# Spreading queries and keys to head groups by 32-row matmuls in a 16-sequence, eight-block forward pass

## The edit

Queries and keys of a group's four heads now come out of the projection in neighbouring rows: the columns of the projection weights (and the biases of the cosine attention) are permuted on the host, before the launch. Group g then needs only rows 32g to 32g+31, so each of its two matmuls takes 32 rows of the table and 32 rows of the operand, and the four groups of one table are issued next to each other. A table shrinks from 128x512 to 128x128. The linear attention's state is masked by a table `own` that follows the new order of the keys' channels. The lists that weave the two fronts and the two backs are new on the three engines; those of the loop are the same.

```diff
-              ("den", HPG * P), ("dense", HPG * P), *((n, GROUPS * P) for n in SPLITS),
+              ("den", HPG * P), ("dense", HPG * P), *((n, P) for n in SPLITS), ("own", P),
...
 PE_RUNS = {
     "fronts": (
-        1, 1, 1, 1, 1, 1, 1, 1, 1, 1, 2, 2, 2, 1, 2, 2, 2, 1, 2, 1, 6, 2, 1, 1, 2, 1, 2, 1, 2, 1, 2, 1, 4, 2, 2,
...
+        1, 1, 1, 1, 1, 1, 1, 1, 1, 1, 2, 2, 2, 1, 2, 2, 5, 1, 5, 2, 1, 1, 2, 1, 4, 1, 2, 1, 2, 1, 2, 1, 3, 2, 2,
...
         def spread_pe(h, first, tables, done):


-            for g in range(GROUPS):
-                for i, table in enumerate(tables):
-                    last = nc.tensor.matmul(h.ps[:, g, :], picks[table][:, g * P:(g + 1) * P], halves_of(h, first + i),
-                                            start=(i == 0), stop=(i == 1))
-                if g % 2:
-                    last.then_inc(done.sem, 1)
+            for i, table in enumerate(tables):
+                for g in range(GROUPS):
+                    last = nc.tensor.matmul(h.ps[:, g, :], picks[table][rows(g, QUAD), :], halves_of(h, first + i)[rows(g, QUAD), :],
+                                            start=(i == 0), stop=(i == 1), skip_group_check=True)
+                    if i == 1 and g % 2:
+                        last.then_inc(done.sem, 1)
...
-            own = C("blk8").unsqueeze(1).broadcast_to([P, PAIR, P]).rearrange("p b (h d) -> p b h d", d=HD)
+            own = C("own").unsqueeze(1).broadcast_to([P, PAIR, P]).rearrange("p b (h d) -> p b h d", d=HD)
...
-    splits = {n: np.zeros((P, GROUPS, P), np.float32) for n in SPLITS}
+    splits = {n: np.zeros((P, P), np.float32) for n in SPLITS}
     for i in range(QUAD // HD):
         for n, mine in (("q_of_high", i < 2), ("q_of_low", i >= 2), ("k_of_high", i % 2 == 0), ("k_of_low", i % 2 == 1)):
-            splits[n][p, head % GROUPS, QUAD * (head // GROUPS) + HD * i + dim] = float(mine)
+            splits[n][p, QUAD * (head % HPG) + HD * i + dim] = float(mine)
...
+    grouped = np.arange(P).reshape(HPG, GROUPS, HD).transpose(1, 0, 2).ravel()
+
     def headed(q, k, v, o):
-        return {"q": q, "k": k, "v": v, "o": o}
+        return {"q": q[:, grouped], "k": k[:, grouped], "v": v, "o": o}
```

More of the change, by code:

```diff
@@ L492, in build @@
             first = cols["const"][2][n][0] - skip
-            picks[n] = nc.alloc_sbuf_tensor_at(f"picks_{n}", [P, HPG * P], F32R, offset=wts_base + 4 * first)
+            picks[n] = nc.alloc_sbuf_tensor_at(f"picks_{n}", [P, cols["const"][2][n][1]], F32R, offset=wts_base + 4 * first)
         weff = sb("weff", [P, 6 * P])
@@ L2023, in _constants @@
             "half": col(0.5), "one": col(1.0), "ln1024": col(np.log(1024.0)), "lin_eps": col(LIN_EPS), "den": den.reshape(P, -1), "dense": dense.reshape(P, -1),
-            **{n: t.reshape(P, -1) for n, t in splits.items()}}
+            "own": (GROUPS * (head[:, None] % HPG) + head[:, None] // HPG == head[None, :]).astype(np.float32), **splits}
 def _rows(v):
@@ L2073 @@
                 "down": _chunks(a["L2_ffn_down_w"].T[None])},
-        "arccos": {"q": qkv3[:, 0:P], "k": qkv3[:, P:2 * P], "v": qkv3[:, 2 * P:], "o": a["L3_attn_w_out"].T,
-                   "bq": b3[0:P, None], "bk": b3[P:2 * P, None], "bv": _rows(b3[2 * P:]), "bo": a["L3_attn_b_out"][:, None]},
+        "arccos": {**headed(qkv3[:, 0:P], qkv3[:, P:2 * P], qkv3[:, 2 * P:], a["L3_attn_w_out"].T),
+                   "bq": b3[0:P][grouped, None], "bk": b3[P:2 * P][grouped, None], "bv": _rows(b3[2 * P:]), "bo": a["L3_attn_b_out"][:, None]},
         "qlora": {"bias": a["L3_ffn_biases"].T, "gamma": a["L3_ffn_ln_gamma"].T, "beta": a["L3_ffn_ln_beta"].T},
```

## The computation

```python
h = NUM_HEADS                                   # 16, so dk = 8
Q = _split_heads(x @ WQ.T, h)
K = _split_heads(x @ WK.T, h)
V = _split_heads(x @ WV.T, h)
scores = jnp.einsum('bhqd,bhkd->bhqk', Q, K) / jnp.sqrt(jnp.float32(dk))
scores = jnp.where(causal, scores, NEG)
m = jnp.max(scores, axis=-1, keepdims=True)
e = jnp.exp(scores - m)
attn = e / jnp.sum(e, axis=-1, keepdims=True)
out = jnp.einsum('bhqk,bhkd->bhqd', attn, V)
...
```

## The kernel as it stood

| | before |
|---|---|
| time, median of 3 runs | 3529.91 us (3520.96 to 3533.36) |
| the profiled execution's own time | 3520.73 us |
| its span | 3518.9 us |
| mean granted TensorE clock | 0.799 |
| TensorE matmuls, busy | 2765.0 us (79%), 18736 instructions |
| TensorE weight loads, busy | 1622.9 us (46%) |
| VectorE, busy | 1817.1 us (52%) |
| ScalarE, busy | 1881.9 us (53%) |
| chain that ended last | PE 54%, ACT 20%, DVE 14%, issue 12% |

### One profiled run, no edit

How to read it: one execution, slowest core, us unless ns; L and a number is a source line. 1 busy time by engine, 2 the same in 40 slices (tenths; PEclk the granted TensorE clock), 3 DMA queues, 4 the chain that set the end, 5 groups by cost and what they waited for, 6 DMA issues and landing times.

```text
span 3518.9 us, 46207 instructions
## 1 busy us (share of the span) xinstructions
PE 2765.0 (79%) x18736; PEld 1622.9 (46%) x18736; DVE 1817.1 (52%) x2770; ACT 1881.9 (53%) x1764; POOL 3.6 (0%) x12
## 2 busy tenths in 40 slices
PE   7999898767987789877898678986789867897215
PEld 4766456343563445634456344553445534454102
DVE  5464655535555455554555445554465544664434
ACT  3433235764357633576335763457534575336994
POOL 0000000000000000000000000000000000000000
PEclk9997989668896688966889668886689866888557
DMA  3000000000000000000000000000000000000000
GB/s 129 1 1 1 19 1 1 1 1 7 1 1 1 1 7 1 1 1 1 7 1 1 1 1 7 1 1 1 1 4 1 1 1 1 4 1 1 0 0 6
DMA packets 4560, 19.38 MB, mean 6 GB/s; under 512 B 609, under 2 KB 865, under 8 KB 3809
## 3 DMA queue, kind: packets, MB, share of 16 engines
q1 hardware_dynamic: 4320, 16.10, 1.2%
HBM read 14.00 MB, written 2.10 MB: 5 GB/s over the span
## 4 chain that ended last, share of the span: by engine, by line
PE 54%; ACT 20%; DVE 14%; issue 12%; DMA 0%; DVEq 0%; ACTq 0%; SPq 0%
ACT back_cosines L1318 7%; PE one_ps L1707 3%; ACT back_cosines L1320 3%; PE two_ps L683 3%; PE one_ps L860 2%; PE two_ps L1273 2%; PE one_ps L683 2%; PE two_ps L555 2%; DVE back_nsum L1328 2%; PE one_ps L835 2%; PE two_ps L908 2%; PE one_ps L841 2%; PE two_ps L999 1%; ACT front_scratch L931 1%; PE two_ps L860 1%
## 5 line engine op out<-in xcount | busy, mean ns | idle before, releaser
L1318 ACT ACTIVATE back_cosines<-back_cosines 128x4096 f32<-128x4096 f32 x128 | 458.0, 3610 | 0.5
L931 ACT ACTIVATE front_scratch<-one_ps 128x1152 f32<-128x1152 f32 x168 | 171.7, 1022 | 267.5 <-PE one_ps L846 267.3
L1328 DVE TENSOR_REDUCE back_nsum<-back_cosines 128x8 f32<-128x2048 f32 x64 | 143.1, 2279 | 246.5 <-ACT back_cosines L1318 246.5
L1320 ACT ACTIVATE back_cosines<-back_cosines,wts 128x4096 f32<-128x4096 f32 x64 | 236.6, 3700 | 5.0 <-DVE back_cosines L1391 4.7
L795 DVE TENSOR_REDUCE front_negm<-one_ps 128x8 f32<-128x1024 f32 (+1 forms) x168 | 203.7, 1220 | 41.0 <-PE one_ps L770 40.0
L835 PE MATMUL one_ps<-ident_bf,mask_q 128*128 128x256 bf16 x480 | 95.1, 307 | 91.4 <-ACT front_scratch L931 79.4
L1707 PE MATMUL one_ps<-front_xn,wts 128*128 128x512 f32 x252 | 139.8, 683 | 31.4 <-DVE front_scratch L1738 31.4
L1273 PE MATMUL two_ps<-back_cosines,back_vs 128*18 128x256 f32 x896 | 91.9, 559 | 70.1 <-DVE back_vs L1340 70.1
L1391 DVE TENSOR_SCALAR back_cosines<-two_ps 128x2048 f32<-128x2048 f32 x56 | 128.3, 2290 | 32.3 <-PE two_ps L1255 32.2
L694 ACT ACTIVATE back_cosines<-two_ps,wts 128x512 fp32r<-128x512 f32 x28 | 19.3, 688 | 230.1 <-PE two_ps L908 230.1
L764 PE MATMUL one_ps<-front_qkr 32*128 32x128 f32 (+1 forms) x896 | 127.3, 390 | 17.9 <-issue 10.3
(11 more groups left out here) (624 smaller groups left out, 6151.4 us busy)
## 6 DMA issues: line engine op xcount, KB each, us to landing
wts<-w_dram SPq DMA_DIRECT2D x1, 4184.0 KB, 18.0
front_xin<-x_dram SPq DMA_DIRECT2D x8, 256.0 KB, 4.4
out_dram<-back_z SPq DMA_DIRECT2D x8, 256.0 KB, 2.0
wts<-w_dram SPq DMA_DIRECT2D x1, 1903.0 KB, 7.1
wts<-w_dram SPq DMA_DIRECT2D x1, 1736.5 KB, 21.8
wts<-w_dram SPq DMA_DIRECT2D x1, 1152.0 KB, 16.6
wts<-w_dram SPq DMA_DIRECT2D x3, 256.0 KB, 8.5
wts<-w_dram SPq DMA_DIRECT2D x1, 516.5 KB, 4.9
```

Of the source, the lines that this page charges most:

```text
L931: nc.scalar.activation(h.probs[:, e % 2, 0:n * HEADW].rearrange("p (k c) -> p k c", c=HEADW), h.ps[:, 0:n, 0:HEADW], ACT.Exp, scale=float( ...
L1318: nc.scalar.activation(cosines, cosines, func, scale=scale).then_inc(h.arc_pass.sem, 1)
L1320: nc.scalar.activation(cosines, cosines, func, scale=scale, bias=C(bias)).then_inc(h.arc_pass.sem, 1)
L1328: nc.vector.tensor_reduce(h.nsum[:, kt, :].rearrange("p (g2 j) -> p j g2", g2=2), h.cosines[:, u % 2, kt * 4 * TOK:(kt + 1) * 4 * TOK].rea ...
```

## Timing with the edit

The edit saved 1.7% of the run time.

| | before | after |
|---|---|---|
| time, median of 4 runs | 3530.12 us (3520.96 to 3533.36) | 3468.01 us (3455.28 to 3481.44) |
| ratio, 95% interval | | 0.9834 (0.9806 to 0.9862) |
| the profiled execution's own time | 3520.73 us | 3460.64 us |
| its span | 3518.9 us | 3458.9 us |
| mean granted TensorE clock | 0.799 | 0.783 |

The account below looks back on a forecast made before the run. TensorE was taken as busiest, with more than half of the chain that ended last. Shorter spread blocks, 60 us after a third off 85, and 3 us of constants, orders -10 to +10, summed to about 65 us: 3465 us, 3415 to 3515.

Parts of the forecast that it names:

- The block's length: Spread of queries and keys on TensorE: eight matmuls take about 1.0 us, half of a block before.
- the gross gain: Shorter spread blocks on TensorE: over 80 blocks some 85 us leave the chain that ended last.
- The deduction: A third taken off the 85 us, leaving 60 us, because two halves share TensorE and one's gain becomes the other's wait.
- the strongest way to a slower kernel: Emptier TensorE drops to half clock in more places; 3 us lost in each of 40 stages gives about 3580 us; slower 0.07.
- The load of constants: First load at the kernel's start, 1903 KB in 7.1 us, loses 704 KB: about 3 us saved.
- The orders at both ends: New orders of the first and last stretch: put at -10 to +10 us.

## Review

### Why the prediction came out right

**The main cause.** A spread block is the eight matmuls of 512 columns that spread the queries, or the keys, of two sequences. The kernel got 62 us faster because the eight run four at a time on different rows of the array: a block in the cosine attention fell from 2.12 to 0.79 us. In a kernel that put the same matmuls all on rows 0 to 31, so that they follow each other, a block took 2.12 to 2.14 us again and the kernel 3615 us. The new orders at the two ends had no part in it that can be measured: alone they gave a ratio of 0.999 (0.997 to 1.001). By pace the factor is four: before, matmuls started 0.23 us apart; in a kernel that issued each block's matmuls twice, sets of four started 0.23 to 0.24 us apart. The Trainium skill ("TensorE: Matmul & The Clock Gate", "Measured speedup vs the span model") states a speedup of 3.07 for four 32-row matmuls of 512 columns. A whole block here, its first and last matmul's latency included, came to less, 2.12 / 0.79 = 2.7, and the pace to more.

**The weights.** The Trainium skill ("TensorE: Matmul & The Clock Gate", "LDWEIGHTS (loading the stationary operand)") says that a load's time goes by its columns and not by its rows. The trace agrees: the loads of 128 rows took 188 ns in the median and those of 32 rows 184 ns, so nothing of the gain comes from shorter single loads.

**The block's length.** The prediction put a block at 1.0 us, somewhat under twice the 0.58 us that eight 32-row matmuls of 256 columns took in the kernel before, and the gross gain at 85 us. (85 us are 80 times half of 2.12 us; its own 2.2 and 1.0 us a block would give 96 us.) The block was shorter: at full clock the eight of 256 columns took 0.53 us, and twice the columns added 0.26 us to that and didn't double it. The 0.80 us that the prediction also showed for them was at half clock. So the gross gain was larger: 1.33 us in each of 80 blocks are 106 us at full clock. Counted over the whole span, with the blocks at half clock as they were, the spread's matmuls kept TensorE busy for 182.6 us before and 67.2 us after, 115 us less.

**The deduction.** It took off 25 us, about a third, because two halves share TensorE. The measured deduction is nearly half, and this is the term that was mis-sized: 106 us and the 2.5 us of the smaller tables at the start, less the 60 us by which the two profiled spans differ, leave 48 us that didn't come out (58 us if 115 us are the gross gain). The gross gain and the deduction were both put too low, by about as much, so the errors cancel; that the time was right to 3 us is luck. The chain that ended last shows what took the place: the spread's matmuls had 157 us of it before and 26 us after, 132 us less, but ScalarE's part rose from 710 to 798 us and that of all other matmuls from 1733 to 1785 us. By estimate the 48 us have two parts.

- Blocks whose gain was hidden behind another engine. A loop turn holds ten blocks, 13.3 us of gross gain. At the same clock of 0.79 a turn fell from 436.6 to 427.7 us, by 8.9 us; 4.4 us, or 26 us in six turns, were hidden. One place is seen in the trace: beside the cosine attention's passes the front's two blocks fell from 3.8 us to 1.2 us each at half clock, 5.1 us together, but of that 1.2 us came out: the cosine pass of VectorE ahead of them came 19.58 us earlier than before (1045.19 to 1025.61 us), and the table load of ScalarE behind them 20.75 us earlier (1056.52 to 1035.77 us). The front's keys were spread by 1033.5 us, and the copy of their first two banks waited for ScalarE, which was in a 3.71 us pass until 1034.8 us.
- The clock, which the prediction had named as the strongest way to a slower kernel and given 3 us in each of 40 stages. It came, but smaller. The granted clock in these traces is either full or half speed, so the time at half is twice the missing share of the mean clock: 2 x (1 - 0.799) x 3518.9 = 1415 us before and 2 x (1 - 0.783) x 3458.9 = 1501 us after. The changed kernel's own executions give the price: 3455.28 us at clock 0.787 and 3481.44 us at 0.776, which is 26 us for 88 us more at half clock, 0.30 us for each. A line through the twelve executions of the three kernels whose blocks ran four at a time and once gives 0.34 us; the profiled execution of the one that issued its matmuls group by group, 13.7 us shorter than the changed kernel's with 68 us less at half clock, gives 0.20 us. For 86 us more the estimate is 26 us, and 17 to 29 us by the other two prices. The loop's third turn, 432.1 us at 0.76 against 427.7 us at 0.79, and the first stretch show where: the first stretch gained 0.8 us, with the clock down from 0.93 to 0.91, where its eight blocks and the smaller tables give 13 us gross, and with the matmuls group by group it took 393.0 us at 0.95 instead of 403.8 us.

That the clock is a cause and no bystander is borne out by giving TensorE more to do. With each set of side-by-side matmuls issued twice a block at full clock grew from 0.74 us in the median (the one in the cosine attention above took 0.79 us) to 1.22 us, 38 us in 80 blocks; the spread's part of the chain rose from 26 to 62 us, and a turn at clock 0.79 from 427.7 to 430.4 us, so the added work wasn't all hidden. But the clock rose, to 0.797 or 0.798 in each of four executions against 0.776 to 0.787, and the kernel took 3467.55 us, as the changed one did. With all eight on the same 32 rows, blocks as long as before the change, the clock was 0.768 and the time at half clock 2 x (1 - 0.768) x 3612.2 = 1676 us, 261 us more than before; at 0.30 us each that is 78 us of the 93 us by which its span was longer. Why the clock fell so far there stays open. How the missing time divides between hidden blocks and clock isn't settled either: the two estimates, 26 us each, stand against 48 to 58 us, and the first counts the loop alone.

**The load of constants.** 704 KB less were predicted to give 3 us. The first copy of the input on VectorE started at 10.15 us instead of 12.64 us, a gain of 2.5 us. Of that the load gave 1.7 us (VectorE's first instruction behind it started at 6.70 instead of 8.39 us); the rest came from VectorE's own copies of the four smaller tables, 0.22 instead of 0.42 us each.

**The orders at both ends.** They were put at -10 to +10 us, and measured as nothing. In one execution of the new spread with the old orders the first stretch ran at clock 0.83 and took 433.8 us, against 403.8 us with the new ones at 0.91; whether that is the order's doing or that execution's stays open, since the four executions of that kernel ranged from 3464.77 to 3494.8 us.

### What to carry to other kernels

A contraction that needs only 32 rows in each of several groups should be laid out so that the groups lie in different rows: here four then ran at the pace of one, and a permutation of the weights on the host and a few small tables were all that it took. Count the gain by the chain, block by block, and take off the places where another engine is the last to be waited for. Then look at the granted clock of each stretch before and after: on this kernel the mean clock fell from 0.799 to 0.783 with the shorter blocks, and by estimate that gave back 17 to 29 us of 106 us gross.

### What the runs showed of the hardware

Groups of rows don't wait for each other. With the matmuls issued group by group, the rounded part and then the rest of one group, all four of the rounded part started at 1009.5 us and all four of the rest at 1009.8 to 1009.9 us. The Trainium skill ("TensorE: Matmul & The Clock Gate", "The mechanism" of its part on packing) states that matmuls start and end in program order; these starts show them out of it across the groups of rows. About ends the trace, in which the ends of matmuls are modelled, shows nothing. On this kernel the order of issue was free to follow other needs: group by group it took 3455.25 us (3446.96 to 3464.87), and table by table 3468.01 us (3455.28 to 3481.44).

The granted clock didn't go by the length of the matmul blocks alone. In a kernel that put all eight matmuls of a block on the same 32 rows, so that they followed each other, a block lasted as long as one with 128 rows (2.12 to 2.14 against 2.12 us), and the kernel's mean clock was 0.768 against 0.799. Also, more work made up for itself: with 640 further matmuls, each block's issued twice, the mean clock was 0.798 against 0.783 and the time 3467.55 us against 3468.01 us, and the executions were closer together, 3462.58 to 3469.65 us against 3455.28 to 3481.44 us.
